# Attention output turned and normalised on VectorE in 32x32 squares, in a two-layer attention and routed feed-forward kernel

**Profile.** How to read it: one execution, slowest core, us unless ns; L and a number is a source line. 1 busy time by engine, 2 the same in 40 slices (tenths; PEclk the granted TensorE clock), 3 DMA queues, 4 the chain that set the end, 5 groups by cost and what they waited for, 6 DMA issues and landing times.

```text
span 655.2 us, 13085 instructions
## 1 busy us (share of the span) xinstructions
PE 572.8 (87%) x4144; PEld 396.1 (60%) x4147; DVE 402.1 (61%) x1353; ACT 247.5 (38%) x482; POOL 271.9 (42%) x322
## 2 busy tenths in 40 slices
PE   7966799999999999999999999886059999999990
PEld 4534477777667667667667666443026666666670
DVE  6372757666775775776766766765824555555562
ACT  2213254554654654655645655553011111111110
POOL 6403122514514614624614614233033666666652
PEclk8978699999999999999999999879569999999996
DMA  6646254653445555545455343642011211111210
GB/s 172 144 116 165 76 127 139 191 145 109 132 139 154 144 128 166 145 126 147 132 126 144 103 126 109 186 183 116 16 34 40 61 58 54 34 49 56 64 50 14
DMA packets 60244, 72.42 MB, mean 111 GB/s; under 512 B 9240, under 2 KB 50588, under 8 KB 59936
## 3 DMA queue, kind: packets, MB, share of 16 engines
q1 hardware_dynamic: 55520, 63.22, 34.5%
q0 software_dynamic: 3648, 8.40, 4.2%
q10 hardware_dynamic: 1024, 0.13, 0.1%
HBM read 53.90 MB, written 19.27 MB: 112 GB/s over the span
## 4 chain that ended last, share of the span: by engine, by line
PE 63%; DVE 13%; DMA 7%; issue 7%; POOL 5%; SPq 3%; ACT 1%; POOLq 0%; DVEq 0%; ACTq 0%
PE bank L681 9%; PE bank L404 8%; PE bank L548 8%; PE bank L699 8%; PE bank L398 6%; PE bank L530 6%; PE bank L507 5%; PE bank L534 3%; PE bank L557 3%; PE bank L393 2%; DMA k_parts<-parts 2%; PE bank L690 2%; DMA bias_qk<-in_bias_qk 2%; PE bank L518 1%; DVE rowmax L1039 1%
## 5 line engine op out<-in xcount | busy, mean ns | idle before, releaser
L790 ACT ACTIVATE probs<-bank 128x512 f32<-128x512 f32 x256 | 151.7, 600 | 170.4 <-PE bank L534 109.0
L1036 DVE CUSTOM_DVE_ANT_0 junk_max<-bank,bias_all 128x256 bf16<-128x256 f32 x256 | 97.1, 419 | 66.3 <-PE bank L507 63.3
L1039 DVE TENSOR_REDUCE rowmax<-bank 128x2 bf16<-128x512 f32 x128 | 87.8, 687 | 50.4 <-PE bank L507 48.8
L530 PE MATMUL bank<-stack 97*128 97x256 bf16 x512 | 116.4, 280 | 0.4 <-ACT probs L790 0.3
L507 PE MATMUL bank<-stack 96*128 96x256 bf16 x512 | 100.1, 278 | 7.3 <-DMA stack<-q_parts 5.2
L681 PE MATMUL bank<-w,o_t 128*128 x152 | 71.0, 610 | 0.8 <-ACT o_t L817 0.6
L398 PE MATMUL bank<-w,w_attn 128*128 128x256 f32 x256 | 69.5, 398 | 1.9 <-ACT w L720 1.1
L548 PE MATMUL bank<-probs,v_ones 128*32 128x256 f32 x1024 | 69.9, 391 | 0.1
L699 PE MATMUL bank<-w,stack 128*128 x304 | 68.8, 379 | 0.4 <-ACT stack L822 0.4
L699 PEld LDWEIGHTS bank<-w,stack 128*128 128x128 f32 x304 | 57.7, 190 | 16.2 <-issue 9.3
L534 PE MATMUL bank<-ident_bf,bias_all 128*128 128x128 bf16 x512 | 65.8, 222 | 0.0
(11 more groups left out here) (147 smaller groups left out, 834.0 us busy)
## 6 DMA issues: line engine op xcount, KB each, us to landing
w<-in_w SPq DMA_DIRECT2D x16, 512.0 KB, 7.9
k_parts<-parts SPq DMA_DIRECT2D x16, 384.0 KB, 3.3
q_parts<-parts SPq DMA_DIRECT2D x16, 384.0 KB, 3.2
stack<-k_parts SPq DMA_DIRECT2D x32, 192.0 KB
stack<-q_parts SPq DMA_DIRECT2D x32, 192.0 KB
stack<-k_parts SPq DMA_DIRECT2D x32, 128.0 KB
stack<-q_parts SPq DMA_DIRECT2D x32, 128.0 KB
w<-in_ctx SPq DMA_DIRECT2D x8, 256.0 KB, 6.8
```

The costliest lines, as they stand in the source:

```text
L530: last = mm(dst, stack_k[0:SHIFT_ROW + 1, n % 2, h, k * P:(k + 1) * P], stack_q[0:SHIFT_ROW + 1, n % 2, h, :], start=True, stop=(a == 1))
L790: nc.scalar.activation(probs[:, U % 2, i, :], b_score[i % 2][:, :], ACT.Exp).then_inc(s_exp, 1)
L1036: last = nc.vector.tensor_tensor_reduce(junk_max[:, TT * (i % 2) + t, :], b_max[i % 2][:, t * SEQ:(t + 1) * SEQ], bias_all[:, b * TT + t, ...
L1039: last = nc.vector.tensor_reduce(rowmax[:, U % 2, TT * i:TT * i + TT], b_max[i % 2][:, :].rearrange("p (t k) -> p t k", t=TT), AX.X, ALU.max)
```

**Timings so far.**

| | before |
|---|---|
| median of 3 runs | 657.53 us (656.9 to 659.01) |
| the profiled execution | 656.99 us, span 655.2 us |
| PE busy in the span | 572.8 us (87%) |
| DVE busy | 402.1 us (61%) |
| ACT busy | 247.5 us (38%) |
| POOL busy | 271.9 us (42%) |

**Task.**

```python
# per layer; q, k, v: [8, 16 heads, 256, 16]
p = jax.nn.softmax(q @ k.T / sqrt(16), axis=-1)      # layer 0 with the masks
out = einsum('nhqk,nhkd->nhqd', p, v).transpose(0, 2, 1, 3).reshape(n, 256, 256)
y = einsum('nle,fe->nlf', out, Wo) + bo              # layer 1: out @ Wo + bo, v with bias bv
```

**Change tried.** The result of `values` is turned on VectorE in 32x32 squares straight from PSUM: partition 32i + r, column 32b + d then holds head i, query 32b + r, dimension d. The reciprocal and the product follow there, and every second unit a second turn in squares writes `o_t`. The rows of `o_t` then stand in another order than before, so the output weights are loaded with their rows in that order, by eight transfers for each matrix instead of one, and the value bias is put in the same order. The transposes and copies of the old path go. The copy of the turned maxima moves from VectorE to ScalarE, and their bank from the values' to one of their own. `project_out` runs one step earlier.

```diff
+            def load_wo(n, s):
+                rows_of = io["w_attn"][n].rearrange("(c u i d) e -> i u d c e", u=2, i=GH, d=HD)
+                for i in range(GH):
+                    for u in range(2):
+                        p0 = SQ * i + HD * u
+                        sp.dma_start(w_attn[p0:p0 + HD, n, :, :], rows_of[i, u]).then_inc(s, 16)
...
-                    load_w(7, s_early)
-                    load_w(3, s_early)
+                    load_wo(7, s_early)
+                    load_wo(3, s_early)
                     sp.dma_start(bias_qk[:, :, :], io["bias_qk"]).then_inc(s_early, 16)
...
-            def turn_normalised(m):
-                pe.wait_ge(s_on, GROUPS * (m + 1))
-                turn(b_six, o_norm).then_inc(s_t2, 1)
...
-            def turn_out(U):
-                for t in range(TT):
-                    last = nc.tensor.transpose(b_out[:, t * P:(t + 1) * P], o_raw[:, t * P:(t + 1) * P], ident[:, :])
...
                     if c >= 1:
-                        if s == 7:
-                            turn_normalised(c - 1)
-                        if s in (9, 10):
-                            project_out(c - 1, s - 9)
+                        if s in (8, 9):
+                            project_out(c - 1, s - 8)
...
-            def read_out(U):
-                nc.scalar.activation(o_raw[:, :], b_val[:, 0:SEQ], ACT.Copy).then_inc(s_oraw, 1)
-            def copy_normalised(m):
-                nc.scalar.activation(o_t[:, :, :].rearrange("p t e -> p (t e)"), b_six[:, :], ACT.Copy).then_inc(s_oT, 1)
+            def copy_max(U):
+                act.wait_ge(s_nt, U + 1)
+                nc.scalar.activation(rowmax_t[:, U % 2, :], b_turn[0:GH * TT, 0:P // 2].bitcast(BF16), ACT.Copy).then_inc(s_ntc, 1)
...
+            def turn_values(U):
+                dve.wait_ge(s_pv, U + 1)
+                nc.vector.transpose(o_turned[:, :], b_val[:, 0:SEQ]).then_inc(s_turned, 1)
...
             def normalise(U):
+                w, u = divmod(g, 2)
+                blocks = o_turned[:, :].rearrange("p (q r) -> p q r", r=SQ)
+                nc.vector.reciprocal(rden[:, :], blocks[:, :, HD]).then_inc(s_rden, 1)
+                nc.vector.tensor_tensor(o_norm[:, w, :].rearrange("p (q r) -> p q r", r=SQ)[:, :, HD * u:HD * (u + 1)],
+                                        blocks[:, :, 0:HD], rden[:, :].unsqueeze(2).broadcast_to([P, SEQ // SQ, HD]), ALU.mult).then_inc(s_on, 1)
+
+            def turn_back(U):
+                nc.vector.transpose(o_t[:, g // 2, :], o_norm[:, g // 2, :]).then_inc(s_oT, 1)
...
             def unseen_rows():
                 dve.wait_ge(s_early, 16 * N_EARLY)
+                for c in range(KC):
+                    last = nc.vector.tensor_copy(bv_rows[...], V["bv1"][...])
+                last.then_inc(s_bvr, 1)
...
-                    if i == 0 and U + 2 < UNITS:
-                        copy_max(U + 2)
-                    if i == 1 and U >= 2:
+                    if i == 3 and U >= 1:
+                        turn_values(U - 1)
+                    if i == 0 and U >= 2:
                         normalise(U - 2)
+                    if i == 1 and U >= 2 and U % 2 == 1:
+                        turn_back(U - 2)
```

More of the change, by code:

```diff
@@ L40 @@
 SRCS = 4
+SQ = 32
 SORTED = (BATCH * SEQ + EXPERTS * (P - 1)) // P
@@ L102, in build @@
         junk_keys = sb("junk_keys", [P, TT, E])
-        o_raw = sb("o_raw", [P, SEQ])
-        rden = sb("rden", [P, TT, GH])
+        o_turned = sb("o_turned", [P, SEQ])
+        rden = sb("rden", [P, SEQ // SQ])
         o_norm = sb("o_norm", [P, TT, E])
@@ L155, in build @@
         z_out, x1g = o_norm[:, 0, :], o_norm[:, 1, :]
+        bv_rows = x2s[:, 1, :]
         bv_wide = x2s[:, 0, :].rearrange("p (c t) -> p c t", c=KC)
@@ L160, in build @@
         b_max, b_score = (bank[0], bank[1]), (bank[2], bank[3])
-        b_val, b_out = bank[4], bank[5]
+        b_val, b_turn = bank[4], bank[5]
         b_six, b_seven = bank[6], bank[7]
@@ L182, in build @@
         s_bias = sem("mask_bias_ready")
-        s_bvt, s_bvw = sem("bv_transposed"), sem("bv_wide_ready")
+        s_bvr, s_bvt, s_bvw = sem("bv_in_row_order"), sem("bv_transposed"), sem("bv_wide_ready")
         s_bvo = sem("bv_through_wo_ready")
@@ L205, in build @@
         s_pv = sem("pv_done")
-        s_oraw = sem("o_raw_ready")
-        s_ot = sem("o_raw_transposed")
+        s_turned = sem("values_turned")
         s_rden = sem("rden_ready")
         s_on = sem("o_norm_ready")
-        s_t2 = sem("o_norm_transposed")
         s_oT = sem("o_t_ready")
@@ L244, in build @@
         V = {n: vec[:, i, :] for i, n in enumerate(VECS)}
-        N_EARLY, N_LATE = 5, 6
+        N_EARLY, N_LATE = 3 + 2 * 8, 6
         block = ctx.enter_context(nc.Block())
@@ L415, in bank_six_left @@
                 if n >= 4:
-                    pe.wait_ge(s_oT, n - 3)
+                    pe.wait_ge(s_full["k"], n)
             def turn_ctx(n):
@@ L477, in project_v @@
                     last.then_inc(s_proj["v"], 1)
-            def turn_normalised(m):
-                pe.wait_ge(s_on, GROUPS * (m + 1))
-                pe.wait_ge(s_full["k"], min(m + 4, NB))
-                if m >= 1:
-                    pe.wait_ge(s_oT, m)
-                turn(b_six, o_norm).then_inc(s_t2, 1)
             def project_out(m, t):
@@ L488, in project_out @@
                 if t == 0:
-                    pe.wait_ge(s_oT, m + 1)
+                    pe.wait_ge(s_oT, 2 * (m + 1))
                     pe.wait_ge(s_full["q"], min(m + 4, NB))
@@ L515, in turn_max @@
                     pe.wait_ge(s_ntc, U)
-                if U >= 4:
-                    pe.wait_ge(s_oraw, U - 3)
-                nc.tensor.transpose(b_val[0:GH * TT, SEQ:SEQ + P // 2].bitcast(BF16), rowmax[:, U % 2, :], ident_bf[:, :]).then_inc(s_nt, 1)
+                nc.tensor.transpose(b_turn[0:GH * TT, 0:P // 2].bitcast(BF16), rowmax[:, U % 2, :], ident_bf[:, :]).then_inc(s_nt, 1)
             def scores(U, i):
@@ L540, in values @@
                 pe.wait_ge(s_exp, GH * (U + 1))
-                pe.wait_ge(s_ntc, min(U + 4, UNITS))
                 if g == 0:
@@ L544, in values @@
                 if U >= 1:
-                    pe.wait_ge(s_oraw, U)
+                    pe.wait_ge(s_turned, U)
                 for k in range(TT):
@@ L550, in values @@
                 last.then_inc(s_pv, 1)
-            def turn_out(U):
-                pe.wait_ge(s_oraw, U + 1)
-                if U >= 1:
-                    pe.wait_ge(s_on, U)
-                for t in range(TT):
-                    last = nc.tensor.transpose(b_out[:, t * P:(t + 1) * P], o_raw[:, t * P:(t + 1) * P], ident[:, :])
-                last.then_inc(s_ot, 1)
             def turn_bias_v():
-                pe.wait_ge(s_early, 16 * N_EARLY)
+                pe.wait_ge(s_bvr, 1)
                 pe.wait_ge(s_full["k"], 3)
                 for c in range(KC):
-                    last = nc.tensor.transpose(b_six[:, c * P:(c + 1) * P], V["bv1"][:, c * P:(c + 1) * P], ident[:, :])
+                    last = nc.tensor.transpose(b_six[:, c * P:(c + 1) * P], bv_rows[:, c * P:(c + 1) * P], ident[:, :])
                 last.then_inc(s_bvt, 1)
@@ L569, in project_bias_v @@
                 pe.wait_ge(s_bvw, 1)
+                pe.wait_ge(s_early, 16 * N_EARLY)
                 pe.wait_ge(s_full["q"], 3)
@@ L577, in keep_busy @@
                 for _ in range(times):
-                    mm(b_out[:, :], junk_max[:, 2, 0:P], junk_max[:, 2:4, :].rearrange("p s e -> p (s e)"), start=True, stop=True)
+                    mm(b_turn[:, :], junk_max[:, 2, 0:P], junk_max[:, 2:4, :].rearrange("p s e -> p (s e)"), start=True, stop=True)
             pe.wait_ge(s_fill, 1)
@@ L617, in _ @@
                         turn_max(U + 2)
-                    if i == 0 and U >= 2:
-                        turn_out(U - 2)
                     if i == 2 and U >= 1:
@@ L642, in _ @@
                     if c >= 1:
-                        if s == 7:
-                            turn_normalised(c - 1)
-                        if s in (9, 10):
-                            project_out(c - 1, s - 9)
-            turn_out(UNITS - 2)
+                        if s in (8, 9):
+                            project_out(c - 1, s - 8)
             values(UNITS - 1)
-            turn_out(UNITS - 1)
-            turn_normalised(NB - 1)
             for t in range(TT):
@@ L750, in take_v @@
                                      b_seven[:, :].rearrange("p (r d) -> p r d", d=HD), ACT.Copy).then_inc(s_v, 1)
-            def read_out(U):
-                act.wait_ge(s_pv, U + 1)
-                if U >= 1:
-                    act.wait_ge(s_ot, U)
-                nc.scalar.activation(o_raw[:, :], b_val[:, 0:SEQ], ACT.Copy).then_inc(s_oraw, 1)
-            def copy_normalised(m):
-                act.wait_ge(s_t2, m + 1)
-                if m >= 1:
-                    act.wait_ge(s_wo, m)
```

(45 more changed lines are left out.)

**Forecast.** TensorE was taken to set the pace between about 75 and 450 us. From 657.5 us, 29 us gained there and 1 at the end, with 3 lost at the start, gave 631 us, 617 to 646 holding it 8 times in 10.

**After the run.** Run time went down by 1.3%.

With the change the kernel took 648.82 us (median of 4 runs, 648.05 to 650.43) against 657.21 us for the kernel before in the same comparison: a ratio of 0.9871, 95% interval 0.9844 to 0.9897. That is 8.4 us faster. The forecast was 631 us, so about a third of the expected gain of 26 us arrived.

What follows compares the result with a forecast made beforehand.

Steps and rivals of the forecast that it cites:

- the first term of the sum: TensorE, 75 to 450 us: removed transposes worth 0.66 us a unit, 41 us over 62 units if all came through.
- 0.18 us a unit: TensorE's growing wait for VectorE's turned maxima: of 0.66 us a unit taken out, a gain of 0.48 was counted.
- nearly 87% busy: VectorE, 75 to 450 us: net 0.4 us more a unit, so 4.8 us of work in 5.5.
- 5.5 or 5.7 us: Unit lengths, 75 to 450 us: 5.5 in VectorE's share, 5.7 from 5.3 us of TensorE work at 93% busy.
- TensorE would be busy 93% instead of 96%: 75 to 450 us: the wait for VectorE's turned maxima should grow, giving 5.3 / 0.93 = 5.7 us a unit.
- the 0.48 us a unit: Gain between about 75 and 450 us, taken over 60 units as 29 us.
- 3 us were forecast to be lost: Start: 16 weight transfers instead of 2 issue the bias transfer 5 to 7 us later, part hidden in its queueing.
- The end, forecast 1 us shorter: The last block's chain loses two copies and gains a turn: 1 us less.

**Why the prediction was wrong.**

The direction was right and the size was not: 631 us (617 to 646) was forecast, 648.8 us measured. That TensorE sets the pace and gets less to do was right. The step that failed is the first term of the sum, what the removed transposes were worth.

**The TensorE work that the change takes out was forecast at 0.66 us a unit (four heads; 64 units), 41 us in all. It was 0.31 us a unit, and 20 to 24 us in all. This is the main cause.** Between the first exponentials of block 1 and block 14, 52 units, TensorE's busy time fell from 311.9 to 295.6 us, from 6.00 to 5.69 us a unit; the forecast had 5.3. The prediction took 0.44 us for a pair of transposes and estimated 0.9 us for four, from rows that give the length of one as 307 and 282 ns. It allowed for some overlap within a group, but not for the overlap of a group's end with the next matmul, and its 0.9 us is above even the row's own busy time (9.5 us for 15 groups, 0.63 us each). In the timeline four of them stand from 274.38 to 274.82 us, 0.11 us each, and a pair holds TensorE for 0.27 us: 21 us for all 192 at 0.11 us each, 24 us with the pairs at 0.27.

With 192 such transposes put back into the new kernel, and nothing else changed, it took 668.3 instead of 648.8 us: 19.5 us, 0.10 us each, uncertain by some 4 us; its trace, 15.6 us longer for 156 of them between blocks 1 and 14, gives 0.10 us too.

The Trainium skill, "TensorE: Matmul & The Clock Gate", Part 4: PE-mode transpose, gives about 275 ns for a 128x128 bf16 transpose in one kernel's context. By this case's trace, where the transposes are of floats, that is near the length of one (279 ns mean in that run) and not what one costs in a row, 0.11 us. The Trainium skill, "Perfetto Trace Analysis", Identifying the Most-Contended Engine, warns that matmul busy time is no good measure of how near TensorE is to its limit, as pipelined instructions look smaller in the trace. Here busy time misleads too, but the other way, in a profile that models the ends of matmuls: 180 of the transposes put back showed 30.5 us busy and cost 0.10 to 0.11 us each, under 20 us.

**A part of what went came back as waits. The forecast had allowed for 0.18 us a unit of this, 9 us over 52 units; it was 5.6 us.** TensorE's idle time between blocks 1 and 14 rose from 11.2 to 16.8 us, so 10.7 of the 16.3 us arrived. Most of the 5.6 us belongs to the four transposes that had stood in each block between a unit's last max scores and the transpose of their maxima. There TensorE waits for a chain of fixed length: 0.31 us from the start of the last matmul to the start of VectorE's reduction, 0.69 or 0.78 us of reduction, 0.05 us to the transpose. In block 8 it took 1.49 us from the first matmul of the step before to that transpose with the four transposes and 1.49 us without. With only these four put back into the new kernel, TensorE was busy 5.2 us more between blocks 1 and 14 (300.8 us), idle 3.8 us less (13.0) and the stretch 1.4 us longer (313.8); the kernel took 651.1 us. So some 3.8 us of that saving had been returned. Taking three of the four out of the kernel before gave 1.4 us for 4 us of work from block 2 to block 14, and nothing at that place in the layer-1 blocks. Its median was 4.6 us lower, of which its trace shows 2.8, and the rest stays unexplained.

**VectorE, forecast to be nearly 87% busy and so to hold TensorE up, was 77% busy from 200 to 300 us, and its new work held TensorE up little.** A turn in squares was priced right (0.44 against 0.41 us). The wait for VectorE's maxima did grow, from 14.5 to 18.2 us (75 to 450 us), but mostly because the four transposes no longer filled it. The share was too high because the unit was thought to shrink to 5.5 or 5.7 us, while it shrank from 6.2 to 6.0. With both turns cut from 256 to 32 columns, 22 us less of VectorE, the kernel took 647.1 us, which its interval doesn't separate from 648.8; the trace between blocks 2 and 14 shortened by 2.1 us, and TensorE's idle time between blocks 1 and 14 fell from 16.8 to 15.1 us. The forecast that TensorE would be busy 93% instead of 96% was nearly right: 94.6% of the stretch between blocks 1 and 14, 96.5% before. But the 0.48 us a unit drawn from it rested on 5.3 us of TensorE work in a unit where 5.69 were left.

**At the start, 3 us were forecast to be lost; 1.3 us were.** The output weights come by 16 transfers instead of 2, and the small bias transfer behind them was issued 8.3 us later, a bit more than forecast, yet landed 0.7 us later: from issue to landing it took 5.21 us instead of 12.83. The mean granted clock of TensorE from 75 to 100 us was 0.92 instead of 0.96, so it spent a little longer at the lower of its two levels (1.2 GHz), behind a stretch from 60 to 75 us in which it was busy 6.2 us instead of 7.2. With the weights loaded by two transfers block 1 began at 85.6 us, as in the kernel before, instead of 87.0; the medians, 647.9 and 648.8, don't separate the two, and part of the longer block 0 stayed (43.3 us, beside 44.3 with 16 transfers and 41.7 before the change).

**The end, forecast 1 us shorter, was 0.7 us longer** from the first exponential of block 14 on. No experiment was made on it. The part behind the last exponential took 206.3 to 208.1 us in the traces of four kernels whose code is the same there (the new one, and those with the four transposes back, the maxima turned later or the weights by two transfers), so 0.7 us is within what single traces scatter.

The sum with what was measured: 10.7 us won between blocks 1 and 14, 1.3 us lost ahead and 0.7 us behind, 8.7 us between the two profiled spans, and 8.4 us between the medians.

The change also moves the copy of the turned maxima from VectorE to ScalarE (205 to 260 ns each) and the output projection one step ahead. Neither was undone by itself. TensorE idled 0.4 us before and 0.6 us after ahead of the scores that read the copied maxima (75 to 450 us), so the slower copy did not hold it up; ahead of the projection it did not idle between blocks 1 and 14, before or after.

Some of the wait can be had: with the transpose of the maxima one step later the kernel took 642.4 us and the idle time ahead of it fell from 18.2 to 2.1 us, while the idle time ahead of the max scores rose from 5.5 to 10.3 us.

**What to carry to other kernels.**

Price work on TensorE by the distance from start to start in a timeline, never by the mean length of a row, and where a change takes instructions out, look at what stands around them. What lies between a producer and a wait for a latency chain of fixed length is free as far as it fits into that wait, and taking it out returns as idling; what lay elsewhere on the pacing engine was worth nearly its full distance here. An engine at three quarters of its time that gets more work need not be the reason when a gain stays out: make the work small and look.

**What the runs showed of the hardware.**

A transpose of 128x128 floats takes 0.11 us of TensorE in a row at a granted clock of 1.00 (the 2.4 GHz level), while its row says 279 to 307 ns. VectorE's turn in 32x32 squares of 128x256 floats takes 442 ns from PSUM and 438 ns from SBUF; of 128x32 floats 208 and 204 ns, so 234 ns go with 224 columns, about 1.04 ns a column, and by a line through these two widths, an estimate, some 0.17 us are there whatever the width. A small transfer issued 8.3 us later, behind 14 more transfers of the same queue, landed 0.7 us later. The chain from TensorE's last matmul through VectorE's reduction to TensorE's next instruction took 0.31 us to the reduction's start, 0.69 or 0.78 us of reduction and 0.05 us behind it.
